# The q, k and v projections of batches 1 to 3 on high and low fp32r parts

**Profiler page.** The page is one execution under the profiler, slowest core; times in us unless marked ns, Lnnn a source line. Parts: engine busy times, 40 slices in busy tenths (PEclk is TensorE's granted clock), DMA queues, the critical chain, the costliest instruction groups (busy, mean ns, idle before and its releaser), DMA issues.

```text
span 248.8 us, 4801 instructions; the slowest of 8 cores (237.7 to 248.8 us)
## 1 busy us (share of the span) xinstructions
PE 213.5 (86%) x1566; PEld 165.1 (66%) x1566; DVE 151.6 (61%) x520; ACT 138.9 (56%) x325; POOL 107.5 (43%) x308
## 2 busy tenths in 40 slices
PE   6969897899979989999989859778879989997961
PEld 6956565655656757676566434557779869996950
DVE  0563382755486754776546566863977666968353
ACT  2200263429767397775576852897767495666120
POOL 1303005767777778577663478878002200200000
PEclk9977999679999999999999995999979999999796
DMA  3877989799982699915999800000000000101011
GB/s 88 227 179 171 245 241 348 251 201 172 350 261 105 166 155 317 349 53 165 150 208 371 256 5 1 0 0 4 0 0 4 0 3 1 42 3 42 0 42 42
DMA packets 29528, 32.46 MB, mean 130 GB/s; under 512 B 5152, under 2 KB 26880, under 8 KB 28928
## 3 DMA queue, kind: packets, MB, share of 16 engines
q1 hardware_dynamic: 28800, 31.64, 47.7%
q10 hardware_dynamic: 704, 0.53, 0.8%
HBM read 27.97 MB, written 4.19 MB: 129 GB/s over the span
## 4 chain that ended last, share of the span: by engine, by line
PE 36%; POOL 18%; SPq 13%; DVE 10%; DMA 9%; issue 8%; ACT 5%; POOLq 0%; DVEq 0%; ACTq 0%
PE bank L1512 10%; PE bank L1499 8%; DMA stack<-qk_d 4%; DMA mk<-in_mask 4%; POOL gd L391 3%; POOL gab L397 3%; PE bank L1289 3%; SPq L323 3%; PE bank L1344 3%; SPq L320 2%; PE bank L1260 2%; POOL gt L399 2%; PE bank L1274 2%; DMA qk_d<-qk_low 2%; PE bank L1316 2%
## 5 line engine op out<-in xcount | busy, mean ns | idle before, releaser
L991 ACT ACTIVATE ring<-ring,nmax 128x256 f32<-128x256 f32 x128 | 56.4, 501 | 24.1 <-DVE nmax L609 24.0
L609 DVE CUSTOM_DVE_ANT_0 ring<-bank,ring 128x256 f32<-128x256 f32 x128 | 46.7, 407 | 15.2 <-PE bank L1274 9.7
L1289 PE MATMUL bank<-ident,ring 128*128 128x128 f32 x256 | 42.3, 290 | 8.1 <-DVE pT L615 3.8
L1289 PEld LDWEIGHTS bank<-ident,ring 128*128 128x128 f32 x256 | 28.7, 144 | 20.6 <-ACT pT L996 8.0
L996 ACT ACTIVATE pT<-bank 128x512 f32<-128x512 f32 x52 | 30.5, 589 | 13.1 <-PE bank L1289 13.0
L1499 PE MATMUL bank<-hT_parts,w_high 128*128 128x256 f32 x128 | 25.5, 298 | 2.4 <-DVE hT_parts L738 2.4
L391 POOL TENSOR_TENSOR gd<-grow,expo 64x1 f32<-64x1 f32 x32 | 19.1, 596 | 16.9 <-DVE grow L526 16.8
L1499 PEld LDWEIGHTS bank<-hT_parts,w_high 128*128 128x128 f32 x128 | 20.8, 201 | 3.6 <-DVE hT_parts L738 2.8
L526 DVE STREAM_TRANSPOSE grow<-gsys 64x32 f32<-64x32 f32 x32 | 6.4, 201 | 27.3 <-POOL gsys L410 27.2
L1260 PE MATMUL bank<-maskb,identb 128*128 128x512 bf16 x64 | 20.0, 395 | 1.9 <-DVE nmax L609 1.8
L1316 PE MATMUL bank<-pT,vt 128*32 128x256 f32 x256 | 18.0, 399 | 3.1 <-ACT pv_sb L1009 1.2
(11 more groups left out here) (175 smaller groups left out, 456.2 us busy)
## 6 DMA issues: line engine op xcount, KB each, us to landing
ring<-in_fside SPq DMA_DIRECT2D x16, 1024.0 KB, 12.6
stack<-qk_d SPq DMA_DIRECT2D x12, 256.0 KB, 6.6
w<-in_W SPq DMA_DIRECT2D x2, 1024.0 KB, 13.6
qk_d<-qk_high SPq DMA_DIRECT2D x6, 256.0 KB, 3.6
qk_d<-qk_low SPq DMA_DIRECT2D x6, 256.0 KB, 3.7
stack<-qk_d SPq DMA_DIRECT2D x12, 128.0 KB, 6.5
xt<-in_x SPq DMA_DIRECT2D x4, 256.0 KB, 8.4
out<-pT SPq DMA_DIRECT2D x4, 256.0 KB, 2.2
```

Of the source, the lines that this page charges most:

```text
L609: nc.vector.tensor_tensor_reduce(out=v, in0=score_ps[h % HG][:, qt], in1=v, scale=-1.0, scalar=ROW_MAX_NEG, op0=ALU.add, op1=ALU.min, accu ...
L991: nc.scalar.activation(v, v, ACT.Exp, bias=nmax[:, b % 2, h, qt:qt + 1], scale=-1.0).then_inc(s_exp, 1)
L1289: ins = nc.tensor.transpose(tp_ps[h % 2][:, kt, qt * P:(qt + 1) * P], ring[:, slot, qt, h % CH, kt * P:(kt + 1) * P], ident[:])
```

**Starting point.**

| | before |
|---|---|
| time, median of 3 runs | 251.06 us (250.25 to 256.43) |
| profiled execution, its time | 251.5 us |
| profiled execution, span of its slowest core | 248.8 us (cores 237.7 to 248.8) |
| PE busy | 213.5 us, 86% |
| PEld busy | 165.1 us, 66% |
| DVE busy | 151.6 us, 61% |
| ACT busy | 138.9 us, 56% |
| POOL busy | 107.5 us, 43% |
| DMA | 32.46 MB, mean 130 GB/s |
| stretch 60 to 95 us: PE, DVE, ACT, POOL | 32.4, 23.0, 25.4, 26.1 us |
| stretch 160 to 200 us: PE, DVE, ACT, POOL | 32.9, 28.3, 28.3, 14.8 us |

**Computes.**

```python
emb = silu(_sin_emb(timestep)) @ W_ada + b_ada
scale, shift = split(emb[:, None, :], 2, axis=-1)
x = _ln(src) * (1.0 + scale) + shift
q = x @ Wq + bq; k = x @ Wk + bk; v = x @ Wv + bv        # 16 heads of 16
scores = einsum('bhqd,bhkd->bhqk', q / sqrt(HEAD_DIM), k) + attention_bias
scores = where(src_mask, -inf, scores)
ctx = einsum('bhqk,bhkd->bhqd', softmax(scores), v)
x = x + (ctx @ Wo + bo)
h = _ln(x) * g2 + beta2
x = x + gelu2(h @ W1 + b1) @ W2 + b2
# then: basis = gram_schmidt(U) @ gram_schmidt(V).T, strength from a small gate
out = x + strength * ((x @ basis @ basis.T[:, :R]) @ resp_w.T + resp_b + safety_bias)
```

**Modification.** For batches 1 to 3 each projection is the sum of three fp32r matmuls (high x high, high x low, low x high). ScalarE rounds the weights and xT to fp32r, VectorE subtracts the rounded from the full ones. The high parts lie where W1 and the first parts of W2 will be loaded; the low parts of the weights overwrite the weights, the low part of xT lies in W2's place. The loads of W1, W2 and the rest wait until the v projection of batch 3 is done. Batch 0 is projected as before.

```diff
+        wqkv_high = lay("wqkv_high", [P, 3, DC, D], w1_at)
+        wqkv_rest = [lay(name, [P, DC, D], wq_at + i * 4 * DC * D) for i, name in enumerate(("wq_rest", "wk_rest", "wv_rest"))]
+        xTs = [lay("xT_high", [P, DC, S], w1_at + 4 * 3 * DC * D), lay("xT_rest", [P, DC, S], w2_at)]
 ...
                 if b == B - 2:
+                    sp.wait_ge(s_vp, B)
                     for dst, src, loaded in loads_rest:
 ...
+            def split_weight(k):                                   # VectorE
+                dve.wait_ge(s_wh, k + 1)
+                if k == 2:
+                    dve.wait_ge(s_vp, 1)
+                w = (wq, wk, wv)[k]
+                nc.vector.tensor_tensor(wqkv_rest[k], w[:], f32(wqkv_high[:, k]), ALU.subtract).then_inc(s_wr, 1)
+            def xT_rest(b):                                        # VectorE
+                dve.wait_ge(s_xTh, b)
+                if b >= 2:
+                    dve.wait_ge(s_vp, b)
+                nc.vector.tensor_tensor(xTs[1], xT[:], f32(xTs[0]), ALU.subtract).then_inc(s_xTr, 1)
 ...
                 reduce_head(b, 3)
                 if prep:
                     xT_out(b + 1)
+                if b == 0:
+                    split_weight(0)
+                    split_weight(1)
                 reduce_head(b, 4)
+                if prep:
+                    xT_rest(b + 1)
                 gs_rows(b, "a")
 ...
                 reduce_head(b, 8)
                 if tail:
                     normalise_ctx(b - 1, 1)
+                if b == 0:
+                    split_weight(2)
                 gs_rows(b, "n")
 ...
+            def round_weight(k):                                   # ScalarE
+                if k < 2:
+                    act.wait_ge(s_load_qk, 16 * 4)
+                nc.scalar.activation(wqkv_high[:, k], (wq, wk, wv)[k][:], ACT.Copy).then_inc(s_wh, 1)
+            def xT_high(b):                                        # ScalarE
+                act.wait_ge(s_xT, b + 1)
+                if b >= 2:
+                    act.wait_ge(s_vp, b)
+                nc.scalar.activation(xTs[0], xT[:], ACT.Copy).then_inc(s_xTh, 1)
 ...
                 copy_pT(b, 0)
                 if tail:
                     pv_out(b - 1, 2)
+                if b == 0:
+                    round_weight(0)
+                    round_weight(1)
                 exp_head(b, 3)
+                if prep:
+                    xT_high(b + 1)
                 copy_pT(b, 1)
 ...
                 exp_head(b, 6)
+                if b == 0:
+                    act.wait_ge(s_load_v, 16 * len(loads_v))
+                    round_weight(2)
 ...
                 target = prep_ps if t == 0 else tp_ps[0] if b == 0 else tail_ps      # project_qk
+                if b >= 1:
+                    pe.wait_ge(s_xTr, b)
+                    pe.wait_ge(s_wr, t + 1)
+                    for n in range(DC):
+                        for c in range(DC):
+                            for k, (kw, kx) in enumerate(HI_LO):
+                                part = wqkv_high[:, t, c, n * P:(n + 1) * P] if kw == 0 else wqkv_rest[t][:, c, n * P:(n + 1) * P]
+                                ins = mm(target[:, n], part, xTs[kx][:, c], start=(c == 0 and k == 0), stop=(c == DC - 1 and k == len(HI_LO) - 1))
+                    ins.then_inc(s_qp if t == 0 else s_kp, 1)
+                    return
 ...
                 target = tp_ps[1] if b == 0 else prep_ps                             # project_v
+                if b >= 1:
+                    pe.wait_ge(s_wr, 3)
+                    for t in range(QT):
+                        for c in range(DC):
+                            for k, (kw, kx) in enumerate(HI_LO):
+                                part = wqkv_high[:, 2, c] if kw == 0 else wqkv_rest[2][:, c]
+                                ins = mm(target[:, t], xTs[kx][:, c, t * P:(t + 1) * P], part, start=(c == 0 and k == 0), stop=(c == DC - 1 and k == len(HI_LO) - 1))
+                    ins.then_inc(s_vp, 1)
+                    return
```

More of the change, by code:

```diff
@@ L110, in sem @@
             return ctx.enter_context(nc.semaphore(name))
-        wq = sb("wq", [P, DC, D]); wk = sb("wk", [P, DC, D]); wv = sb("wv", [P, DC, D]); wo = sb("wo", [P, DC, D])
-        w1 = sb("w1", [P, DC, F]); w2 = sb("w2", [P, FC, D]); wada = sb("wada", [P, 2, 2 * D])
+        wq = sb("wq", [P, DC, D]); wk = sb("wk", [P, DC, D]); wv = sb("wv", [P, DC, D]); wo = sb("wo", [P, DC, D]); wq_at = nc.sbuf_base - 4 * 4 * DC * D
+        w1 = sb("w1", [P, DC, F]); w1_at = nc.sbuf_base - 4 * DC * F; w2 = sb("w2", [P, FC, D]); w2_at = nc.sbuf_base - 4 * FC * D; wada = sb("wada", [P, 2, 2 * D])
         wada_at = nc.sbuf_base - 4 * 2 * 2 * D
@@ L214, in attention_block_kernel @@
         s_stats6 = sem("s_stats6"); s_stats = sem("s_stats"); s_reduced = sem("s_reduced"); s_ptd = sem("s_ptd"); s_xT = sem("s_xT")
-        s_qev = sem("s_qev"); s_kev = sem("s_kev"); s_v = sem("s_v"); s_xres = sem("s_xres"); s_rec = sem("s_rec"); s_ctxn = sem("s_ctxn"); s_x2 = sem("s_x2")
+        s_qev = sem("s_qev"); s_wh = sem("s_wh"); s_wr = sem("s_wr"); s_xTh = sem("s_xTh"); s_xTr = sem("s_xTr"); s_kev = sem("s_kev"); s_v = sem("s_v"); s_xres = sem("s_xres"); s_rec = sem("s_rec"); s_ctxn = sem("s_ctxn"); s_x2 = sem("s_x2")
         s_xn = sem("s_xn"); s_exp = sem("s_exp"); s_pta = sem("s_pta"); s_pvc = sem("s_pvc"); s_ctxT = sem("s_ctxT")
```

**Forecast.** Attention was taken as bound by TensorE's in-order list and the VectorE-GpSimd Gram-Schmidt chain, side by side. 251.1 + 2.7 (link) - 0.6 (TensorE gain) = 253.2, lowered to 252.6 us for later waits; range 248.8 to 256.5 us.

**Outcome.** Slower: a run takes 0.69% more time than it did.

| | before | changed |
|---|---|---|
| time, median of 20 runs each | 249.80 us (247.54 to 260.68) | 251.60 us (249.26 to 259.15) |
| ratio | | 1.0069, 95% interval 1.0041 to 1.0098 |
| profiled execution: time, span of the slowest core | 251.5, 248.8 us | 250.26, 248.4 us |
| PE busy, that core | 213.5 us | 210.7 us |
| DVE busy, ACT busy, that core | 151.6, 138.9 us | 155.5, 142.2 us |

The change made the kernel slower by 0.7%, about 1.7 us. One disturbance has to be known for what follows: in many of the experiments' runs the cores of a die ran at a mean granted clock near 0.85 instead of 0.95, so the stretches of the experiments are read from the undisturbed cores alone, those whose mean clock was above 0.9, and whole times are leaned on only where said.

The account below looks back on a forecast made before the run.

Parts of the forecast that it names:

- The new link: Ahead of place a in batches 1 and 2: xT's rounding and subtraction delay the Gram-Schmidt chain, about 1.35 us each, +2.7 us.
- two operations of 0.68 us: Batch 2, xT's rounding and subtraction behind head 3's exponentials: at most 0.68 us each, from 105.54 to 106.9.
- TensorE saves 9 x 0.30 us: Projections of batches 1 to 3: fp32r matmuls hold TensorE 1.43 us instead of 1.73 us, saving 2.7 us of TensorE time.
- 0.6 us count: Batches 1 and 2: k and v gain 0.3 us each, q nothing; half of these four gains counted.
- The weight splits of batch 0: Batch 0: three roundings and three subtractions cost nothing, since GpSimd starts its first step only at 39.79, after batch 1's mask.
- later waits: Behind the delayed steps: some of the delay is taken up, lowering the sum from 253.2 to 252.6 us.
- The feed-forward part: Behind the attention stage: unchanged, its weights arrive early enough.

**Why the time came out 0.7% higher, and where the prediction held.**

The main cause: xT, the input of the projections, is now split into a rounded high part (ScalarE) and a low part (VectorE, by subtraction), and the subtraction was put ahead of a Gram-Schmidt transpose in VectorE's list. That delays the chain of Gram-Schmidt steps between VectorE and GpSimd, which sets the pace, by 1.07 us in batch 1 (from place u to place u) and 0.82 us in batch 2 (up to place t), while the cheaper products sit on TensorE, which is not last at the ends of these stretches. In batch 0 the median core lost another 1.2 us, most of it because TensorE ran at half clock in a stretch where it is waited for. Each batch has eight such steps, at the places a, c, m, n, p, q, t, u of VectorE's list.

**The new link costs about 1.35 us in each of two batches.** Right in mechanism, too large in size: 1.07 and 0.82 us. The mechanism was shown twice: with the subtraction moved behind the transpose of that place batch 1 took 32.15 us instead of 32.96 (31.89 before the change), and with the split of xT as the only edit, all products left in fp32, it took 32.95 us. The estimate added up two operations of 0.68 us. Rounding and subtraction (0.63 and 0.69 us) overlap a little with what stands before and behind them, and GpSimd's first operation came 1.15 us later; the steps behind it in the same stretch gave back 0.08 us in batch 1 and 0.33 us in batch 2.

**TensorE saves 9 x 0.30 us, of which 0.6 us count.** The first figure was somewhat high: 0.21 to 0.22 us each where it was read, since q and k took 1.51 and 1.52 us against 1.73 us. The 0.6 us were wrong. With fp32 products and the xT split alone, batches 1 and 2 took the same time as with fp32r products, to 0.01 us. TensorE's gain there is worth nothing, for at the ends of these stretches VectorE waits for GpSimd's step in both kernels.

**The weight splits of batch 0 cost nothing.** This is the step that failed. It held for q and k: on core 3 they were done by 34.3 us, and GpSimd got the mask and began its first step only at 37.1 us. It missed the time behind. The stretch from place c to u of batch 0 grew from 24.96 to 26.17 us in the median: 0.31 us between m and n, where v's weight is now subtracted in VectorE's list ahead of n, and 0.87 us between n and p. With xT split alone and no weight split that stretch took 24.84 us, so the loss comes with the weight splits and the products made from them.

Between n and p it is the clock. TensorE now waits 1.2 to 3.1 us for v's low part, depending on the core, and on seven of eight cores the granted clock was 0.50 (1.2 GHz) in some or all of n to p; these took 4.69 to 6.48 us, the core that kept the full clock 3.82 us. Before the change four of eight cores had their slow clock mostly ahead of n, where GpSimd ended last anyway, and only two needed over 4.2 us. The order of the work costs little: in two kernels whose batch 0 is this one from place c on, four cores that kept the clock by themselves needed 24.95 to 25.03 us from c to u, and with 16 spare transposes in TensorE's wait, the four cores that weren't delayed by them needed 24.95 to 25.10 us. At full clock about 0.2 us of the loss remain, against 24.80 to 24.85 us on the best cores before.

Why the slow clock falls on n to p so much more often is only in part known. With v's weight split ahead of its need the wait for it was gone, but TensorE stood up to 3.3 us for VectorE's work on the heads instead, and the loss stayed, 26.42 us. What the traces show is that an earlier wait of 2 to 3 us around place c, which four of eight cores had before the change and three of four with xT split alone, is on none of the eight after it; on those cores the slow clock came early and was mostly over by place n. No run tested that by itself. The size isn't firm either: in the second kernel with the same c to u (the subtraction of xT moved behind place a, nothing else) three of six cores kept the full clock, and the median from c to u was 25.6 us instead of 26.2 us.

On the clock itself: on the worst core of the changed kernel the stretch behind the wait ran at 0.50 and the one from c to m ahead of it near 1.00, and the same eight score matmuls took 2.08 us against 1.13 us. The Trainium skill, page "TensorE: Matmul & The Clock Gate", section "What's actually happening", states that the array's clock is gated by a monitor of how busy TensorE has recently been, that the throttled state is the default, and that activity lifts it. The trace agrees in that the 0.50 came behind waits. The length of the one wait does not tell whether it comes: behind 1.19 us the clock fell on one core, and behind 2.93 us it stayed at 1.00 on another.

**The sum.** Forecast was +1.5 us. Measured was +1.7 us, from a ratio of 1.0069. The stretches add up to 1.21 + 1.07 + 0.82 - 0.17 - 0.4 = 2.5 us for a median core from place c of batch 0 on. The last two terms are t of batch 2 to c of batch 3, and from there to the end; no run tested what gave them. The slowest core of a run isn't the median one, and the start up to place c varies by 8 to 9 us between cores, so 2.5 and 1.7 us are not the same quantity. That the total was close is partly luck. The forecast was 2.7 us of link, 0.6 us of gain and 0.6 us taken up by later waits. It was too high by 0.4 us on the link (2 x 1.15 us at place a) and by 0.4 us on the later waits (0.4 us given back in the two stretches and 0.6 us behind them). It was too low by the 0.6 us of a gain that isn't there and by the 1.2 us of batch 0 that were put at nothing. That leaves it 1.0 us short of the median core, and why the whole time grew by less than the median core is open. The feed-forward part was left alone, as forecast: the load of its weights, now behind v of batch 3, delayed nothing that shows, and from place c of batch 3 to the end it took 106.1 against 106.5 us.

**What to carry to other kernels.**

When two engines hand a chain back and forth, look up each place of the chain in the lists of both and put new work behind the place where its reader allows it; moving one subtraction behind the transpose gave back 0.8 us per batch here. Before pricing a saving on an engine, look at what its followers wait for in that stretch: if that is another engine, the saving is idle time, however busy the engine looks (91% of the stretch from 60 to 95 us here, on the core of the page). And ask of every wait that a change gives TensorE, or takes from it, which stretch lies behind it: the clock can fall there, and it costs time only where TensorE is waited for (n to p of batch 0 took 3.82 us at full clock and 6.48 us at half).

**What was unexpected of the hardware.**

Behind waits of TensorE of 1.2 to 3.3 us the granted clock stood at 0.50 for about 3 us and more on some cores, and stayed at 1.00 on others that ran the same program. One core of the changed kernel had 0.50 from n to p of batch 0 and another kept 1.00 there; from place c to u these two cores of one execution took 27.68 and 25.03 us. Where TensorE waited 2.0 to 3.0 us around place c instead, the slow clock lay in a stretch that GpSimd ends, and n to p took 3.8 to 4.2 us (seven cores of two kernels). Twelve fp32r matmuls of 256 columns took 1.51 us where four fp32 products of the same size took 1.73 us, so that three fp32r matmuls for one fp32 product save 0.22 us per projection of this size, 0.66 us for the three that share an xT. The split of that xT takes two operations, 0.63 us on ScalarE and 0.69 us on VectorE. And with the subtraction moved behind the transpose, an operation of GpSimd that takes 0.18 us elsewhere took 0.36 us on all six undisturbed cores while VectorE subtracted.
